# Sandwich layer (decay attention, 2:4 gated FFN): weight loads cast on the way to SBUF, attention steps placed by a three-engine plan, last block by row tiles

**Trace summary.** One profiled execution on the slowest core, in us unless ns is written; L12 is line 12 of the kernel. 1 busy time (PEld: TensorE's weight loads), 2 busy tenths in 40 slices (PEclk: granted clock), 3 DMA queues, 4 the chain that ended last, 5 costly groups with the idle time before them and its releaser, 6 DMA issues.

```text
span 2984.9 us, 31018 instructions; the slowest of 8 cores (2974.2 to 2984.9 us)
## 1 busy us (share of the span) xinstructions
PE 2705.2 (91%) x12544; PEld 1226.4 (41%) x12544; DVE 976.6 (33%) x1106; ACT 561.7 (19%) x785; POOL 120.2 (4%) x230
## 2 busy tenths in 40 slices
PE   0066698899999999999999999999999999999995
PEld 0032243344444444444444444444444444444442
DVE  6455477677332233233233223323001001001002
ACT  5453354653200000000000000000001001001002
POOL 3000000000001000000000000000000000000000
PEclk9998899999999999999999999999999999999998
DMA  9999997776879463364264244042847656657632
GB/s 162 161 169 195 205 291 219 212 227 181 224 201 181 86 106 60 61 106 65 56 106 72 49 78 78 15 122 95 305 184 256 236 196 255 228 208 253 230 122 85
DMA packets 78973, 473.40 MB, mean 159 GB/s; under 512 B 8688, under 2 KB 8688, under 8 KB 50288
## 3 DMA queue, kind: packets, MB, share of 16 engines
q1 hardware_dynamic: 46288, 336.65, 33.1%
q0 software_dynamic: 32544, 134.76, 28.1%
HBM read 506.50 MB, written 125.83 MB: 212 GB/s over the span
## 4 chain that ended last, share of the span: by engine, by line
PE 75%; DMA 9%; DVE 6%; ACT 5%; issue 3%; another core or an unknown queue 2%; SPq 0%; POOL 0%; ACTq 0%; DVEq 0%; POOLq 0%
PE ps L522 29%; PE ps L493 23%; PE ps L496 23%; DMA yd<-xt 5%; DMA xt<-x 2%; DMA guc<-gu 2%; DMA wpk<-guc 1%; ACT L761 1%; DVE S L567 1%; DVE st6a L582 1%; DVE xt L591 1%; ACT vst L729 1%; DVE h L612 1%; ACT sg L761 0%
## 5 line engine op out<-in xcount | busy, mean ns | idle before, releaser
L493 PE MATMUL ps<-vT,wpk 128*128 128x512 bf16 x4096 | 1569.5, 383 | 83.6 <-DMA wpk<-guc 47.9
L496 PE MATMUL ps<-vT,wpk 128*128 128x512 bf16 x4096 | 1568.9, 383 | 0.0
L522 PE MATMUL ps<-wdb,hsb 128*128 128x512 bf16 x4096 | 884.2, 379 | 0.0
L493 PEld LDWEIGHTS ps<-vT,wpk 128*128 128x128 bf16 x4096 | 404.2, 99 | 583.9 <-issue 112.6
L496 PEld LDWEIGHTS ps<-vT,wpk 128*128 128x128 bf16 x4096 | 404.0, 99 | 489.9 <-issue 18.3
L522 PEld LDWEIGHTS ps<-wdb,hsb 128*128 128x128 bf16 x4096 | 400.8, 98 | 483.3
L612 DVE TENSOR_TENSOR h<-sg,ps 128x512 bf16<-128x512 f32 x256 | 175.7, 687 | 1074.6 <-ACT sg L761 1072.8
L761 ACT ACTIVATE sg<-ps 128x512 f32<-128x512 f32 x256 | 151.5, 598 | 1255.3 <-PE ps L496 1253.8
L812 DVE BATCH_NORM_STATS2 st6z<-zb 128x6 f32<-128x512 f32 x64 | 43.1, 689 | 700.3 <-ACT zb L794 700.3
L467 PE MATMUL ps<-eye_s,vst 128*128 128x128 bf16 x256 | 21.7, 252 | 166.1 <-ACT vst L740 166.1
L794 ACT COPY zb<-ps 128x512 f32<-128x512 f32 x64 | 36.9, 583 | 714.9 <-PE ps L522 714.9
(11 more groups left out here) (61 smaller groups left out, 766.6 us busy)
## 6 DMA issues: line engine op xcount, KB each, us to landing
wdb<-wdc SPq DMA_DIRECT2D x64, 2048.0 KB, 8.5
wpk<-guc SPq DMA_DIRECT2D x96, 1024.0 KB, 11.6
wpk<-gu POOLq DMA_DIRECT2D x80, 512.0 KB, 13.0
hsd<-h SPq DMA_DIRECT2D x64, 512.0 KB, 5.0
wdc<-wd POOLq DMA_DIRECT2D x64, 512.0 KB, 17.4
hsb<-hsd SPq DMA_DIRECT2D x32, 1024.0 KB, 11.1
guc<-gu POOLq DMA_DIRECT2D x48, 512.0 KB, 154.1
xt<-x SPq DMA_DIRECT2D x16, 1024.0 KB, 15.2
```

What stands on the lines that cost most here:

```text
L493: t.matmul(gp[q % 3], wp[:, 256 * k:256 * k + 128], mv, start=(k == 0), stop=(k == KT - 1), skip_group_check=True)
L496: mm = t.matmul(pp[q % 3], wp[:, 256 * k + 128:256 * k + 256], mv, start=(k == 0), stop=(k == KT - 1), skip_group_check=True)
L522: mm = t.matmul(z, hsb[sc][:, c * G + rt * 128:c * G + rt * 128 + 128], wdb[n % NWB][:, c * HD + q * 512:c * HD + q * 512 + 512], start=(s ...
```

**Old kernel.**

- time, median of 3: 2991.69 us
- profiled execution: its own time / its span: 2986.44 us / 2984.9 us
- busy: PE, DVE, ACT: 2705.2, 976.6, 561.7 us
- PE busy in 0-150, 150-400, 400-900, 900-2900 us: 5.6, 180.1, 464.5, 2000.0 us
- granted clock in 180-400 us / from 900 to 2900 us: 0.83 to 0.87 / 1.00
- PE busy in 2900-2960 / 2960-2985 us: 54.95, 0.00 us
- DMA share in 0-400 us / 600-700 / 1200-2000 us: 0.91 to 1.02 / 0.79 / 0.37
- first x tile on its way (x to xt): 4.45 to 26.93 us
- VectorE on one tile: three multiplies and adds 2.29 each, two scans 4.42 each, sum 2.29, y 2.35: 20.3 us
- cast from f32 to the bf16 copy in DRAM (guc), issue to landing: 154.1 us, median of 48

**Computes.**

```python
def attn(x, weight, bias, dv):          # x: (4, 4096, 2048), S = 2048
    # mask: j >= i;  dv0, dv1 = clip(dv, 0.9, 1.0)
    Wr = where(mask, w0[:, None] * dv0 ** (j - i), 0)
    Wc = where(mask, w1[None, :] * dv1 ** (j - i), 0)
    return einsum('bes,st->bet', x, Wr + Wc) + bias

def ffn(x, w_gate, w_up, w_down):       # w_gate, w_up: (2048, 8192); w_down: (8192, 2048)
    h = silu(x @ w_gate) * (x @ w_up)
    return sparsify_2to4(h) @ w_down    # of each 4 neighbours the 2 largest |h| stay

x = x + layernorm(attn(layernorm(x)))
x = x + layernorm(ffn(layernorm(x)))
```

**Change tried.** The bf16 copy `guc` of the first 24 weight chunks is gone. GpSimd's queue loads all 96 + 40 weight chunks from the f32 input straight into SBUF, with the cast in the DMA. Three more weight buffers lie in the part of `vT` that groups 2 and 3 fill later, and serve once, so 9 loads can be out before the first slot; `vT` is laid out by group. The 64 casts of the down weight, 34 of which were issued during phase 1, are now all issued in phase 2, two to a weight load. `LEAD` is gone: `plan()` simulates the three engines and gives each slot its steps on VectorE (in front of the slot's multiply), ScalarE and TensorE (transposes). The attention's row sums write to a scratch tile instead of `u` and `vst`, its variance comes from ScalarE's squares for all tiles (was `bn_stats` on VectorE from tile 4 on), and the first scan of S0 comes ahead of that of S1. The last down block runs its last two weight chunks row tile by row tile, and the y rows of the last two tiles get buffers of their own.

```diff
-            _g, _i, [q for q in range(NSLOT) if _i in TRAN[q]])
+BUF = [n if n < NWP + NE else (n - NWP - NE) % NWP for n in range(NL)]
...
+def landed(n):
+    return 32 * sum(BUF[m] == BUF[n] for m in range(n + 1))
...
+C0, SC0, SC1, MW, MB, TT, YY, F1, F2, F3, R2, V1, V2, CV, TR = range(15)
+CHAIN = [C0, SC0, SC1, MW, MB, TT]
+ACTS = [CV, R2, V1, V2, F3, F2, F1]
+US = {C0: 2.4, SC0: 4.5, SC1: 4.5, MW: 2.4, MB: 2.4, TT: 2.5, YY: 2.7, F1: 2.6, F2: 3.3,
+      F3: 2.2, R2: 3.4, V1: 3.7, V2: 2.3, CV: 2.0, TR: 1.7}
+CHUNK, SILU, HMUL, MASK, LOAD = 6.93, 0.95, 0.75, 7.0, 6.0
+def plan():
+    vec, sca, ten = ([[] for _ in range(NSLOT)] for _ in range(3))
+    end, x_in, chunk, silu, hmul = {}, {i: 6.0 + 4.0 * i for i in range(4)}, {}, {}, {}
+    nxt = [0] * 15
+    def at(i, k):
+        return 0.0 if i < 0 else end.get((i, k), 1e9)
+    def ready(i, k):
+        return {F1: max(x_in.get(i, 1e9), at(i - 1, F2)), F2: at(i, F1),
+                F3: max(at(i, F2), at(i - 1, SC1)), R2: at(i, TT), V1: at(i, YY),
+                V2: max(at(i, V1), at(i - 1, TR)), CV: at(i, TR),
+                TR: max(at(i, V2), at(i - 1, CV)),
+                C0: max(at(i, F3), at(i - 1, TT)),
+                SC0: max(at(i, C0), at(i - 1, YY) if i == NG else 0.0),
+                SC1: max(at(i, SC0), at(i - 1, YY)), MW: at(i, SC1), MB: at(i, MW),
+                TT: at(i, MB), YY: at(i, R2)}[k]
+    def give(table, q, i, k, t):
+        end[i, k] = t + US[k]
+        nxt[k] += 1
+        table[q].append((i, k))
+        return end[i, k]
+    tp = ta = tv = 0.0
+    qp = qa = qv = 0
+    while nxt[CV] < NT:
+        t = min(tp, ta, tv)
+        if t == tp:
+            g, sp = UNITS[qp // 4]
+            free = qp < 3 or hmul.get(qp - 3, 1e9) <= t
+            has_v = sp or qp % 4 or at(4 * g + 3, CV) <= t
+            i = nxt[TR]
+            if i < NT and ready(i, TR) + 0.5 <= t and (free or not has_v):
+                tp = give(ten, qp, i, TR, t)
+            elif free and has_v:
+                tp = chunk[qp] = t + CHUNK
+                qp += 1
+            else:
+                tp += 0.1
+        elif t == ta:
+            todo = [k for k in ACTS if nxt[k] < NT and ready(nxt[k], k) + 0.5 <= t]
+            if chunk.get(qa, 1e9) <= t and (qa < 2 or hmul.get(qa - 2, 1e9) <= t):
+                ta = silu[qa] = t + SILU
+                qa += 1
+            elif todo:
+                i, k = nxt[todo[0]], todo[0]
+                ta = give(sca, qa, i, k, t)
+                if k == V2 and i in X_NEXT:
+                    x_in[X_NEXT[i]] = max(ta, at(i, YY) + LOAD) + LOAD
+            else:
+                ta += 0.1
+        else:
+            n = sum(nxt[k] for k in CHAIN)
+            if silu.get(qv, 1e9) <= t:
+                tv = hmul[qv] = t + HMUL
+                qv += 1
+                tv += MASK if qv % 4 == 0 else 0.0
+            elif nxt[YY] < NT and ready(nxt[YY], YY) + 0.2 <= t:
+                tv = give(vec, qv, nxt[YY], YY, t)
+            elif n < 6 * NT and ready(n // 6, CHAIN[n % 6]) + 0.1 <= t:
+                tv = give(vec, qv, n // 6, CHAIN[n % 6], t)
+            else:
+                tv += 0.1
+    return vec, sca, ten
...
+X_NEXT = {X_PREV[i]: i for i in X_PREV}
+VEC, SCA, TEN = plan()
+Y_AT = {i: q for q in range(NSLOT) for i, k in VEC[q] if k == YY}
+V_AT = {i: q for q in range(NSLOT) for i, k in SCA[q] if k == V2}
+for _g in range(NG):
+    assert all(any(i == j for _q in range(4 * K0 * _g + 1) for j, _ in TEN[_q])
+               for i in range(4 * _g, 4 * _g + 4)), _g
...
+        xt += [AA("xt2", D, F32, R1 + 32768), AA("xt3", D, F32, R2_ + 57344)]
         w0b = AA("w0b_s", D, BF16, R1 + 40960)
         w1b = AA("w1b_s", D, BF16, R1 + 45056)
         bb = AA("bb_s", D, BF16, R1 + 49152)
         u_ = AA("u", D, BF16, R1 + 53248)
         vst = AA("vst", D, BF16, R1 + 57344)
         vT = AA("vT", KT * R, BF16, R2_)
-        wpk = [AA(f"wpk{i}", KT * 256, BF16, R3 + 8192 * i) for i in range(NWP)]
+        wpk = [AA(f"wpk{i}", KT * 256, BF16,
+                  R3 + 8192 * i if i < NWP else R2_ + 32768 + 8192 * (i - NWP))
+               for i in range(NWP + NE)]
...
+        junk = AA("junk", D, BF16, R4 + 26624)
...
+        yb = [AA(f"yb{i}", D, F32,
+                 R2_ + 49152 + 8192 * i if i < 2 else R3 + 32768 + 8192 * (i - 2))
+              for i in range(4)]
...
             p.dma_start(out=bb[:, :], in_=bb_d[:, :]).then_inc(d_cg, 16)
-            for i in range(4):
+            for i in range(2):
                 p.wait_ge(d_x[i], 16)
             HB = KT * 128
-            for c in range(4 * K0):
-                for q in range(2):
-                    p.dma_start(out=guc_d[c, :, q * HB:(q + 1) * HB],
-                                in_=gu_d[c, :, q * HB:(q + 1) * HB]).then_inc(d_pc[c], 16)
             def cast_wd(n):
                 blk, q = n // 4, n % 4
             def load_w(n):
                 c = LOADS[n]
-                p.wait_ge(s_gu, LAST[n - NWP] + 1)
+                if PREV[n] >= 0:
+                    p.wait_ge(s_gu, LAST[PREV[n]] + 1)
                 for q in range(2):
-                    p.dma_start(out=wpk[n % NWP][:, q * HB:(q + 1) * HB],
+                    p.dma_start(out=wpk[BUF[n]][:, q * HB:(q + 1) * HB],
                                 in_=gu_d[c, :, q * HB:(q + 1) * HB]
-                                ).then_inc(d_wg[n % NWP], 16)
+                                ).then_inc(d_wg[BUF[n]], 16)
+            for m in range(NLW):
+                load_w(m)
             n = 0
-            for u in range(K0, NG * K0 - 1):
-                p.wait_ge(s_gu, 4 * u)
-                for _ in range(2):
-                    cast_wd(n)
-                    n += 1
             for m in range(NLW, NL):
                 load_w(m)
-                if n < 8 * NSC:
-                    cast_wd(n)
-                    n += 1
+                for _ in range(2):
+                    if n < 8 * NSC:
+                        cast_wd(n)
+                        n += 1
             assert n == 8 * NSC, n
             def load_y(i):
...
-                if i >= 2:
+                b = i % 2 if i < NT - 2 else i - NT + 4
+                if b >= 2:
+                    b_done(p, (NB * NSC - 1) // NWB * NWB - 1)
+                elif i >= 2:
                     p.wait_ge(s_o, 3 * (i - 1))
-                p.dma_start(out=yb[i % 2][:, :],
-                            in_=y_d[i * 128:i * 128 + 128, :]).then_inc(d_yb[i % 2], 16)
+                p.dma_start(out=yb[b][:, :],
+                            in_=y_d[i * 128:i * 128 + 128, :]).then_inc(d_yb[b], 16)
             load_y(0)
...
-                if i + 2 < NT:
+                if i + 2 < NT - 2:
                     load_y(i + 2)
+                if i == NT - 5:
+                    load_y(NT - 2)
+                    load_y(NT - 1)
...
             for u in range(NU):
                 g, sp = UNITS[u]
                 for r in range(4):
                     q = 4 * u + r
-                    for i in TRAN[q]:
+                    for i, _ in TEN[q]:
                         transposes(i)
                     n = load_of(u, r)
-                    wp = wpk[n % NWP]
-                    if n < NLW:
-                        t.wait_ge(d_w[n % NWP], 16 * (n // NWP + 1))
-                    else:
-                        m = NLW + (n % NWP - NLW) % NWP
-                        t.wait_ge(d_wg[n % NWP], 32 * ((n - m) // NWP + 1))
+                    wp = wpk[BUF[n]]
+                    t.wait_ge(d_wg[BUF[n]], landed(n))
                     if sp == 0 and r == 0:
                         t.wait_ge(s_vcp, 8 * (g + 1))
                     if q >= 3:
                         t.wait_ge(s_silu, q - 2)
                         t.wait_ge(s_h, q - 2)
                     for k in range(KT):
-                        mv = vT[:, k * R + g * G:k * R + g * G + G]
+                        mv = vT[:, (g * KT + k) * G:(g * KT + k) * G + G]
                         t.matmul(gp[q % 3], wp[:, 256 * k:256 * k + 128], mv,
...
+            def down(b, sc, rt, q):
+                z = bank[2 * rt + q]
+                n = b * NSC + sc
+                if sc == 0:
+                    if b:
+                        t.wait_ge(s_zc, 8 * (b - 1) + 2 * rt + q + 1)
+                    elif rt == 0:
+                        t.wait_ge(s_vcp, 2 * NT)
+                    elif q == 0:
+                        t.wait_ge(s_silu, NSLOT - 3 + rt)
+                        t.wait_ge(s_h, NSLOT - 3 + rt)
+                for c in range(8):
+                    mm = t.matmul(
+                        z, hsb[sc][:, c * G + rt * 128:c * G + rt * 128 + 128],
+                        wdb[n % NWB][:, c * HD + q * 512:c * HD + q * 512 + 512],
+                        start=(sc == 0 and c == 0), stop=(sc == NSC - 1 and c == 7),
+                        skip_group_check=True)
+                if sc == NSC - 1:
+                    mm.then_inc(s_z, 1)
```

(162 more changed lines are left out.)

108 lines of the change are left out of this document (28 added, 80 removed).

**Estimate beforehand.** TensorE was taken to bound the kernel from 900 us on, with gains before that and in the tail: 2992 less 115 for phase 1 and 16 for the tail gave 2861 us, predicted as 2862, range 2825 to 2915.

**Outcome.** The kernel now needs 3.2% less time.

The changed kernel takes 2897.32 us (median of 4 runs, 2892.06 to 2901.45) where the kernel before took 2992.28 us beside it: a ratio of 0.9681, 95% interval 0.9661 to 0.9700, about 95 us faster. In the profiled executions the slowest core spans 2892.8 us (2984.9 before). The later runs were made on two other chips, where the kernel before took about 2985 and 2986 us; so each of them is told by its ratio to the kernel before beside it, from which disturbed executions are left out, and turned into us with 2992.

A forecast was written before the change was run, and what follows sets the result against it.

The forecast's parts named there:

- First slot at 131 us: Start of phase 1: x (27 us), a layernorm (about 8), four VectorE tiles of 20.3, last normalising and transposes (about 15).
- Phase 1 bound by the DMA engines: Phase 1: 87 x 7.6 = 660 us of DMA flow after 137 us, ending at 797 us at best; about 115 us saved.
- the price of contention: End of phase 1: about 840 us with contention and engines left idle while buffers are full, against 797 at best.
- A load of 6.4 us: Direct weight loads in phase 1: each costs all 16 DMA engines 6.4 us, from 24.1% of 160 us over six.
- Down casts fit in phase 2: Phase 2: the moved down casts fit there, as its DMA share was 0.37.
- The tail: After TensorE stops: early y loads and row tiles finished in turn leave about 14 of 30 us, a gain of 16.
- The strongest way to the other side: Phase 1: loads at 8.6 us per MB make it DMA-bound until about 1050 us, giving 3070 us; chance of slower 0.03.

**Why the prediction was right, and where it missed.**

**The main cause.** Most of the gain of 95 us comes of giving up the bf16 copy in DRAM: all gate and up weights are loaded straight from f32. With this part alone put into the kernel before (direct loads, three more buffers, the down casts moved to phase 2) it saved 77 us (ratio 0.9742). 35 us of it are the earlier first slot (161.3 to 126.6 us) and 38 us fewer waits for weights (47.9 to 10.3). For the first, ScalarE had stood still for 36.3 us until x tile 4 landed at 138.8 us, behind a y store that SyncE's queue let out at 93.84 us only, as the reads of the copy stood ahead of it; with direct loads the store left at 50.15 us and that wait is gone. The moved down casts gave none of these two: before, the first of them was issued at 411.1 us, and all waits for weights were over at 373 us, as the last chunk of the copy landed at 372. But the direct loads fit only without them: with 34 down casts put back into phase 1 of the changed kernel it took 130 us more. What the three more buffers gave was not tried apart. The new end adds 12 to 13 us. The three-engine plan adds about 6, which the intervals do not resolve, and without the direct loads it made phase 1 no shorter (plan and new end together with the DRAM copy kept: ratio 0.9981).

**Direction and size.** The forecast was 2862 us in a range of 2825 to 2915; 2897.32 was measured. The range holds it, but the gain was put at 130 us and was 95.

**First slot at 131 us: the number was right, by luck.** It started at 133.6 us on the slowest core. The terms were an x tile at 27 us (its first layernorm step began at 15.2), a layernorm, four tiles of 20.3 us on VectorE, and 15 us behind. The chain in the trace ran otherwise: through the y store of tile 0 (11.57 us) and the x loads of two later tiles (12.79 and 13.10 us), whose row sums the plan sets on ScalarE ahead of group 0's last steps. What these added about made up for the 12 us that x came early. The forecast path is that of the direct loads with the old order: there no x load holds ScalarE, the four tiles come to TensorE every 22.3 us, and the first slot starts at 126.6 us.

**Phase 1 bound by the DMA engines: mis-sized, and by another path.** The prediction reckoned that phase 1 ends at 811 us if weights arrive, at 797 at best by the DMA engines, and allowed "about 840 with contention". Reckoned the same way, the start of the down product less 160 slots, phase 1 ended at 1991.9 - 1106 = 886 us on the slowest core; and for before, where the prediction has 958 us, 965 (it took 2948 us for TensorE's end, where the chain leaves TensorE; the last matmul starts at 2954.6). So 79 us were saved, not 115. The term that failed is the price of contention, 29 us allowed and 75 measured: waits for attention tiles behind the first slot (37.1), for weights (15.2) and for VectorE (6.4), 2.6 of a later start, and some 14 of a lower clock (0.93 between 250 and 450 us; 71 matmuls about 0.43 us apart in place of 0.216 make 14.5). The idea had been that full DMA engines would hold up weights. But up to 880 us TensorE never waited for one, at 6.74 us a load for slots of 6.91; both waits for weights came where phase 2 begins. It was the small transfers beside the loads that suffered, and the sum has no term for tiles that come late. A y store took 11.3 us and the x load into the same buffer 12.9, where the plan allows 6 each, so tiles came late to transposes that stand at fixed places in TensorE's order. With half the weight bytes and the same plan these waits fell to 12.5 us and the whole kernel took 45 us less. With all bytes and the old order of the attention they were 17.4 us, though the transfers were as slow; what that order loses instead are 27.0 us of waits for VectorE.

**A load of 6.4 us: close.** It was read from a stretch where loads ran nearly alone, 24.1% of 160 us for six. In the full stretch it was 6.74. Over 96 loads that is 33 us more DMA work, which TensorE did not feel as a wait for weights before 880 us, as a load was still shorter than a slot.

**Down casts fit in phase 2: nearly.** The DMA share there rose from 0.37 to 0.51 (1200-2000 us) with TensorE busy throughout. Only where phase 1 turns into phase 2 did TensorE wait, 9.5 and 5.6 us for weights. There each load begins to be followed by two down casts. A wait of 8.4 us stayed at that place with half the weight bytes in phase 1, so the casts are the likely reason, though no run shows it. That moving them matters was not said, and it does: with 34 of them back in phase 1 the kernel takes 130 us more and is slower than before.

**The tail: 30 to 14 us forecast, 30.3 to 17.0 measured**, a gain of 13 for 16. With the old end put back it was 28.6 us, 9.0 of it a load of y rows.

**The strongest way to the other side** was a DMA-bound phase 1 at 8.6 us per MB, to 3070 us. The price did not come about: in the full stretch it was 6.45 us per MB. But the kernel with the down casts back in phase 1 went that way, to a ratio of 1.0116.

**Still open.** How much of the 35 us at the start is order in SyncE's queue, and how much the load on the DMA engines, was not tried apart. The traces set the first y store 44 us sooner (93.84 to 50.15 us) and 16 us shorter (26.4 to 10.4), and the x load behind it 5 us shorter (18.4 to 13.1); so the order looks like the larger share, and a y store issued ahead of the reads of the copy would have tested it. A plan with the transfers' loaded durations was not tried either.

**What to carry to other kernels.**

Add up what all transfers of a stage cost the DMA engines, and compare it with the stage's compute time, before trading a staging copy for repeated casting loads: here 6.74 us a load against 6.91 a slot just fitted, and only because 34 other casts had moved out of the stage. In a stage with a DMA share near 1.0, look also at small transfers with a round trip (a store and then a load into the same buffer), not only at the big stream that fills it: here a static plan that reckoned with 6 us for each met 11 to 13, and lost on waits for tiles what it had won on VectorE. In a queue that works in order, look at what stands behind a transfer that waits for a slow producer: here a y store left 44 us late behind reads of a copy that was still being cast. And a plan of the engines' order is worth little while a transfer sets when its input comes: with the copy kept the same plan delayed the first slot by 50 us.

**What the runs showed of the hardware.**

- A cast from f32 in DRAM to bf16 in DRAM costs the DMA engines more than the same cast into SBUF: 24.0% of 200 us for 6.29 MB written is 7.6 us per MB (before, 600-800 us), against 6.45 us per MB into SBUF (195.6 us for 30.31 MB) under a fuller load. Packets are of the same size in both (3.64 KB); the tensors are not the same.
- The same transfer takes very different times by what runs beside it: a y store of 1 MB had a median of 11.3 us with full weight loads, and 6.1 us with half of them.
- A wait of TensorE costs more than its own length. The timeline of TensorE after, around one wait for a tile (start, us, what; idle before in brackets):

```profile
252.10 0.38 PE L522 MATMUL ps<-vT,wpk 128*128 128x512 bf16 x1
260.77 1.86 PE L499 MATMUL ps<-eye_s,vst 128*128 128x128 bf16 x16 [8.29 <-ACT vst L761]
262.43 0.63 PE L519 MATMUL ps<-vT,wpk 128*128 128x512 bf16 x1
262.86 0.63 PE L522 MATMUL ps<-vT,wpk 128*128 128x512 bf16 x1
...
264.47 0.38 PE L522 MATMUL ps<-vT,wpk 128*128 128x512 bf16 x1
264.69 0.38 PE L519 MATMUL ps<-vT,wpk 128*128 128x512 bf16 x1
```

  Behind an idle time of 8.29 us matmuls run 0.43 us apart, the lower of the two clock levels (1.2 GHz against 2.4), and from 264.47 us on 0.216 again. The Trainium skill ("TensorE: Matmul & The Clock Gate", Terms) describes a monitor that watches how busy the array is and passes half of the clock pulses, 4 of 8, when it gates; this spacing agrees with that half.
